# Level 64 of a triangular inverse on all four quadrants of the array, with reordered convolution taps

## What was changed

At the last level the turned inverse is kept for two heads at once, one on partitions 0 to 63 and one on 64 to 127. There are 4 transposes where there were 8, and a copy of 128x256 where there was one of 64x512. `join_y` has 4 products of 128 columns, spread over both halves of the rows, where there were 2 of 256 columns; `join_h` writes its 8 products alternately to both halves of the partitions of two banks. The second `join_h` starts after both halves of `join_w`, and the product with R starts after both parts of HT. The copy `gx` on GpSimd has a wider half. The scaled eps is computed on ScalarE, behind `square_q(1)`, and no longer on DVE. The three taps of q0 no longer stand together: `add_heads` and `add_eps` stand between them. The taps of q1, q2 and q3 are interleaved, and the last tap of q3 stands behind the first of two `silu`.

```diff
+LATER_TAPS = KV_TAPS + [("q0", 1), ("q0", 2), ("q0", 3), ("q1", 1), ("q1", 2), ("q2", 1), ("q1", 3), ("q2", 2), ("q3", 1),
+                        ("q2", 3), ("q3", 2), ("q3", 3)]
...
 # turn_h
-                            for h in range(GRP):
-                                c0 = (b * GRP + h) * HALF
-                                last = pe.transpose(bankY[0][0:HALF, c0:c0 + HALF], HF[0:HALF, b, h], ident[0:HALF, 0:HALF])
+                            for h in range(GRP // 2):
+                                c0 = (b * GRP // 2 + h) * HALF
+                                two = HF[0:HALF, b, 2 * h:2 * h + 2].rearrange("p h t -> p (h t)")
+                                last = pe.transpose(bankY[0][:, c0:c0 + HALF], two, ident[0:HALF, 0:HALF])
 # join_y
-                            n = GRP * HALF
-                            mm(bankY[1 - b][HALF:, 0:n], lhsT=g[0:HALF, b, HALF:], rhs=Hn[0:HALF, b * n:(b + 1) * n],
-                               start=True, stop=True).then_inc(gh_ready.sem, 1)
+                            for i, side in enumerate(sides):
+                                gk = g[side, b, HALF:] if i == 0 else gx[chain % 2][side, b, HALF:]
+                                last = mm(bankY[1 - i][HALF:, b * P:(b + 1) * P], lhsT=gk, rhs=Hn[side, b * P:(b + 1) * P],
+                                          start=True, stop=True)
 # join_h
-                            w_done.wait(pe, chain, 4 + b + 1)
+                            w_done.wait(pe, chain, 6)
...
-                                last = mm(bankH[b][0:HALF, h * HALF:(h + 1) * HALF], lhsT=W2[HALF:, b, h], rhs=HF[HALF:, b, h],
+                                c0 = (b * GRP + h) // 2 * HALF
+                                last = mm(bankH[h % 2][sides[h % 2], c0:c0 + HALF], lhsT=W2[HALF:, b, h], rhs=HF[HALF:, b, h],
 # product with R
-                        tts_done.wait(pe, chain, b + 1)
+                        tts_done.wait(pe, chain, 2)
 # copy_hn, ScalarE
-                        fn(Hn[0:HALF, :], bankY[0][0:HALF, :], ACT.Copy).then_inc(hn_copied.sem, 1)
+                        fn(Hn[:], bankY[0][:, 0:Hn.shape[1]], ACT.Copy).then_inc(hn_copied.sem, 1)
 # ScalarE, behind square_q(1)
+                    qss_done.wait(act, chain, 2)
+                    var_done.wait(act, last_step, 1)
+                    fn(eps8[:], qss[:].rearrange("p b h -> p (b h)"), ACT.Copy, scale=4 * EPS_O * D, bias=EPS_K * 4 * EPS_O * D)\
+                        .then_inc(eps_done.sem, 1)
 # DVE
                 if run and build is not None:
-                    taps("q0")
+                    taps(1)
                 if finish and chain >= 2:
                     add_heads(chain - 2)
+                if run and build is not None:
+                    taps(1)
                 if finish:
                     add_eps(last_step)
+                if run and build is not None:
+                    taps(1)
...
-                    taps("q1")
-                    taps("q2")
-                    taps("q3")
+                    taps(8 if run else 9)
...
                     silu(qT[bp_][:, 0:2], 2, 2, 2)
+                    taps(1)
                     silu(qT[bp_][:, 2:4], 4, 2, 3)
...
-                    ts(eps8[:], qss[:].rearrange("p b h -> p (b h)"), EPS_K, 4 * EPS_O * D, ALU.add, ALU.mult).then_inc(eps_done.sem, 1)
```

More of the change, by code:

```diff
@@ L63 @@
 FINISH = {"O0"}
+KV_TAPS = [("k", 1), ("v", 1), ("k", 2), ("v", 2), ("k", 3), ("v", 3)]
+FIRST_TAPS = KV_TAPS + [(tile, i) for tile in ("q0", "q1", "q2", "q3") for i in (1, 2, 3)]
+LATER_TAPS = KV_TAPS + [("q0", 1), ("q0", 2), ("q0", 3), ("q1", 1), ("q1", 2), ("q2", 1), ("q1", 3), ("q2", 2), ("q3", 1),
+                        ("q2", 3), ("q3", 2), ("q3", 3)]
 CHAIN = {"T0", "T1", "QK0", "QK1", "KS0", "KS1", "g0", "g1"}
@@ L160, in build_program @@
         gram = [sb(f"gram{i}", B, P) for i in range(2)]
-        gx = [sb(f"gx{i}", B, HALF) for i in range(2)]
+        gx = [sb(f"gx{i}", B, P) for i in range(2)]
         gbd = sb("gbd", B, P)
@@ L179, in build_program @@
         cum_rows = nc.dram_tensor("cum_rows", (NC, B, HKV, GRP * P), F32, kind="Internal").ap()
-        Hn = sb("Hn", B * GRP * HALF)
+        Hn = sb("Hn", B * GRP * HALF // 2)
         W0 = sb("W0", B, GRP, HALF)
@@ L558, in join_y @@
                         if lv == 2:
-                            n = GRP * HALF
-                            mm(bankY[1 - b][HALF:, 0:n], lhsT=g[0:HALF, b, HALF:], rhs=Hn[0:HALF, b * n:(b + 1) * n],
-                               start=True, stop=True).then_inc(gh_ready.sem, 1)
+                            for i, side in enumerate(sides):
+                                gk = g[side, b, HALF:] if i == 0 else gx[chain % 2][side, b, HALF:]
+                                last = mm(bankY[1 - i][HALF:, b * P:(b + 1) * P], lhsT=gk, rhs=Hn[side, b * P:(b + 1) * P],
+                                          start=True, stop=True)
+                                if b == B - 1:
+                                    last.then_inc(gh_ready.sem, 1)
                             continue
@@ L566, in join_y @@
                                 side = sides[i]
-                                gk = g[side, b, side] if i == k else gx[chain % 2][side, b]
+                                gk = g[side, b, side] if i == k else gx[chain % 2][side, b, 0:HALF]
                                 last = mm(bankY[1 - i][own, b * P // 2:(b + 1) * P // 2], lhsT=gk, rhs=turned[side, b, :, k],
@@ L1225, in emit, with taps @@
                     bp_, bj, bc = build % 2, group(build), chunk(build)
[L1227 to L1241, removed]
+                def taps(n):
+                    order = LATER_TAPS if run else FIRST_TAPS
+                    sums = [tap for tap in order if tap[1] < TAPS - 1]
+                    for _ in range(n):
+                        tile, i = order[taken[0]]
+                        taken[0] += 1
+                        m = CH.index(tile)
+                        view = conv_bank(tile, build)[:, 0:B * XW].rearrange("p (b t) -> p b t", b=B)
+                        if i == 1:
+                            tap0_done.wait(dve, build, m + 1)
+                        else:
+                            tap_sum.wait(dve, build, sums.index((tile, i - 1)) + 1)
+                        done = tap_sum if i < TAPS - 1 else taps_done
+                        stt(out=conv[:, m], in0=view[:, :, HALO - i:XW - i],
+                            scalar=w_conv[:, bj * TILES + m, TAPS - 1 - i:TAPS - i], in1=conv[:, m],
+                            op0=ALU.mult, op1=ALU.add).then_inc(done.sem, 1)
                 def silu(dst, m, n, k):
@@ L1261, in join_w @@
                         else:
-                            ts(W2[HALF:, i].rearrange("p h m -> p (h m)"), y[HALF:, 0:GRP * HALF], -1.0, None, ALU.mult)                                .then_inc(w_done.sem, 1)
+                            ts(flat(W2[HALF:])[:, i:B * GRP:2], y[HALF:, 0:B * P].rearrange("p (a m) -> p a m", m=HALF), -1.0, None, ALU.mult)                                .then_inc(w_done.sem, 1)
                 def keep_v():
@@ L1282, in substitute @@
                                 .then_inc(z_done.sem, 1)
+                taken = [0]
                 if build is not None:
-                    taps("k", "v")
+                    taps(6)
                 if run:
@@ L1337, in emit @@
                     if chain is None:
-                        taps("q0")
-                    taps("q1")
-                    taps("q2")
-                    taps("q3")
+                        taps(3)
+                    taps(8 if run else 9)
                     if chain is None:
@@ L1366, in emit @@
                         last.then_inc(r_done.sem, 1)
-                    qss_done.wait(dve, chain, 2)
-                    var_done.wait(dve, last_step, 1)
-                    ts(eps8[:], qss[:].rearrange("p b h -> p (b h)"), EPS_K, 4 * EPS_O * D, ALU.add, ALU.mult).then_inc(eps_done.sem, 1)
[L1371 to L1376, removed]
+                    ht_joined.wait(dve, chain, 6)
+                    ttf_done.wait(dve, chain, 2)
+                    for i, side in enumerate(sides):
+                        heads = slice(i, B * GRP, 2)
+                        tt(out=flat(HT[0:HALF])[:, heads, HALF:], in0=bankH[i][side, 0:B * P].rearrange("p (a m) -> p a m", m=HALF),
+                           in1=flat(DT[p][0:HALF])[:, heads, HALF:], op=ALU.mult).then_inc(tts_done.sem, 1)
                 if run and not build:
@@ L1578, in cross_gram @@
                             pool.wait_ge(ln_rs, chunk(chain - 2) + 1)
-                    nc.gpsimd.tensor_copy(gx[bp_][sides[0]], gram[bp_][sides[1], :, sides[1]]).then_inc(gx_done.sem, 1)
+                    nc.gpsimd.tensor_copy(gx[bp_][sides[0], :, 0:HALF], gram[bp_][sides[1], :, sides[1]]).then_inc(gx_done.sem, 1)
                     gx_done.wait(pool, build, 1)
-                    nc.gpsimd.tensor_copy(gx[bp_][sides[1]], gram[bp_][sides[0], :, sides[0]]).then_inc(gx_done.sem, 1)
```

(1 more changed line is left out.)

## What the kernel has to compute

```python
q, k, v = jnp.split(_causal_dwconv_silu(x @ qkv_w.T, conv_w), [H * DK, H * DK + HKV * DK], axis=-1)   # 4 taps
q = _l2norm(q) * DK ** (-0.5);  k = _l2norm(k)
def step(Sstate, inp):
    q_t, k_t, v_t, a_t, b_t = inp
    Sstate = Sstate * a_t[..., None, None]
    delta = (v_t - jnp.einsum('bhk,bhkv->bhv', k_t, Sstate)) * b_t[..., None]
    Sstate = Sstate + jnp.einsum('bhk,bhv->bhkv', k_t, delta)
    return (Sstate, jnp.einsum('bhk,bhkv->bhv', q_t, Sstate))
o = o * jax.lax.rsqrt(jnp.mean(o * o, axis=-1, keepdims=True) + EPS) * out_norm_w
return (o * jax.nn.silu(g)).reshape(B, S, H * DV) @ o_w.T
```

## The kernel as it stood

| | us |
|---|---|
| median of three runs | 656.79 (655.52 to 657.9) |
| profiled execution: own time | 654.17 |
| its span | 652.4 |
| TensorE busy (PE) | 595.6, 91% |
| VectorE busy (DVE) | 551.9, 85% |
| ScalarE busy (ACT) | 442.6, 68% |
| GpSimd busy (POOL) | 322.7, 49% |

### Its profile

One profiled execution on the slowest core, in us unless ns is written; L12 is line 12 of the kernel. 1 busy time (PEld: TensorE's weight loads), 2 busy tenths in 40 slices (PEclk: granted clock), 3 DMA queues, 4 the chain that ended last, 5 costly groups with the idle time before them and its releaser, 6 DMA issues.

```text
span 652.4 us, 15567 instructions
## 1 busy us (share of the span) xinstructions
PE 595.6 (91%) x5073; PEld 490.3 (75%) x5073; DVE 551.9 (85%) x2056; ACT 442.6 (68%) x1510; POOL 322.7 (49%) x408
## 2 busy tenths in 40 slices
PE   6667899999989999999899999998999886999996
PEld 6555768776968787769687868696878663999995
DVE  2988989999999999999999999999999975555554
ACT  3434759796867697868676978686779695462331
POOL 2536282846472728374727293737272822143332
PEclk9668999999999999999999999999999997999999
DMA  7250100030111010201110101010000220000000
GB/s 241 101 98 5 62 1 34 2 82 1 35 34 35 32 33 3 80 4 33 34 47 20 34 3 34 1 34 9 26 8 29 92 103 0 2 1 2 17 18 33
DMA packets 11951, 23.85 MB, mean 37 GB/s; under 512 B 2144, under 2 KB 5600, under 8 KB 11488
## 3 DMA queue, kind: packets, MB, share of 16 engines
q1 hardware_dynamic: 11872, 22.87, 12.1%
HBM read 21.75 MB, written 1.11 MB: 35 GB/s over the span
## 4 chain that ended last, share of the span: by engine, by line
PE 67%; DVE 14%; issue 7%; ACT 7%; POOL 3%; DMA 0%; SPq 0%; POOLq 0%; DVEq 0%; ACTq 0%
PE bank L491 8%; PE bank L726 6%; PE bank L510 6%; PE bank L808 6%; PE bank L712 5%; PE bank L740 4%; DVE conv L1239 3%; PE bank L824 3%; PE bank L733 3%; ACT bank L997 2%; PE bank L621 2%; PE bank L689 2%; PE bank L702 2%; PE bank L592 2%; PE bank L612 2%
## 5 line engine op out<-in xcount | busy, mean ns | idle before, releaser
L1239 DVE SCALAR_TENSOR_TENSOR conv<-bank,w_conv,conv 128x256 f32<-128x256 f32 x288 | 128.7, 478 | 10.6 <-ACT conv L868 5.3
L1656 POOL TENSOR_TENSOR HF<-zsub,cst 128x256 f32<-128x256 f32 x32 | 22.5, 723 | 142.2 <-DVE zsub L1281 142.2
L1277 DVE TENSOR_TENSOR zprod<-sub,zsub 128x20 f32<-128x20 f32 (+15 forms) x512 | 81.2, 199 | 0.0
L1281 DVE TENSOR_REDUCE zsub<-zprod 128x4 f32<-128x20 f32 (+15 forms) x512 | 75.3, 188 | 0.0
L491 PE MATMUL bank<-xb_hi,w_hi 128*128 128x262 f32 x192 | 64.4, 336 | 6.2 <-ACT bank L997 4.6
L868 ACT ACTIVATE conv<-bank,w_conv 128x256 f32<-128x256 f32 x96 | 43.7, 469 | 29.0 <-PE bank L491 21.5
L510 PE MATMUL bank<-wo,OT 128*128 128x256 f32 x256 | 61.6, 385 | 0.0
L1552 POOL TENSOR_TENSOR rms<-ssum,pw 128x8 f32<-128x8 f32 x16 | 26.2, 1636 | 69.8 <-DVE ssum L1215 69.8
L491 PE MATMUL bank<-xb_lo,w_hi 128*128 128x262 f32 x192 | 56.4, 294 | 0.0
L491 PE MATMUL bank<-xb_hi,w_lo 128*128 128x262 f32 x192 | 56.0, 292 | 0.0
L1590 POOL TENSOR_TENSOR sub<-coef 128x256 f32<-128x256 f32 (+1 forms) x64 | 55.6, 888 | 0.0
(11 more groups left out here) (178 smaller groups left out, 1893.3 us busy)
## 6 DMA issues: line engine op xcount, KB each, us to landing
DT<-cum_rows SPq DMA_DIRECT2D x16, 512.0 KB, 4.9
w_raw<-wqkvT SPq DMA_DIRECT2D x3, 768.0 KB, 7.4
wg_raw<-wgT SPq DMA_DIRECT2D x4, 512.0 KB, 5.6
wo<-owT SPq DMA_DIRECT2D x4, 512.0 KB, 5.0
x_res<-xtok SPq DMA_DIRECT2D x2, 512.0 KB, 6.1
ff_all<-wgateT SPq DMA_DIRECT2D x1, 1024.0 KB, 4.7
ff_all<-wupT SPq DMA_DIRECT2D x1, 1024.0 KB, 8.3
ff_all<-wdownT SPq DMA_DIRECT2D x1, 1024.0 KB, 10.2
```

Source lines behind the costliest of these rows:

```text
L1239: stt(out=conv[:, m], in0=view[:, :, HALO - i:XW - i], scalar=w_conv[:, bj * TILES + m, TAPS - 1 - i:TAPS - i], in1=conv[:, m], op0=ALU.mu ...
L1277: tt(out=zprod[:, b, :, 0:t + 1], in0=sub[:, b, :, t, 0:t + 1], in1=zsub[:, b, :, 0:t + 1], op=ALU.mult).then_inc(z_prod.sem, 1)
L1281: nc.vector.tensor_reduce(zsub[:, b, :, t + 1], zprod[:, b, :, 0:t + 1], AX.X, ALU.add)\
```

## Measured

Change in run time: +2.6%.

The changed kernel took 674.45 us (669.01 to 678.43), the kernel before 656.88. The ratio is 1.026, with a 95% interval of 1.018 to 1.035. Measured again beside one of the experiments it took 678.2 us, 1.035 times the kernel before (1.028 to 1.043). The profiled execution has a span of 676.6 us where the one before had 652.4.

A forecast was written before the change was run, and what follows sets the result against it. The prediction took PE's own list and a loop through DVE, nearly tied, to bound the kernel. To 656.8 us it added +0.5 us in some 13 steps (+6.5), less about 1 us in the last step: 662 us, range 651 to 668.

The forecast's parts named there:

- the late bank of q0: Second turn of q: third tap of q0 ends about 0.55 us later, so its bank comes free later.
- PE's list and DVE's loop are nearly tied: In the 16 steps, PE's own list and a loop through DVE nearly tie, meeting at the second turn of q.
- the products of level 64 get shorter side by side: Last level on PE: both products, about 1 us each per step, each become about 0.5 us shorter.
- interleaved taps cost DVE 0.8 us less in a step: DVE's taps: 0.41 us each interleaved against 0.50 dependent, saving some 0.8 us of DVE's time in a step.
- the missing eps: The scaled eps leaves DVE, which saves 0.2 us more of DVE's time in a step.
- the taps of q0, parted by the addition of the heads, hold up the second turn of q: Heads' addition (0.68 us) and eps precede q0's last tap, delaying the turn, ACT's squares, and q2 and q3 projections.
- the scaled W comes 1.0 us later in a step: Sum of delays on the tied path per step; shorter product and missing eps give back about half.
- The wait forecast at 0.65 us for the tanh: Behind the first silu, DVE waits some 0.65 us instead of 0.33 for the tanh after q3's last tap.
- The net delay, forecast at +0.5 us for each step: What remains of W's 1.0 us delay after about half is given back: +0.5 us in some 13 steps, +6.5 us.
- the sum: Whole kernel: 656.8 us plus 6.5 us over some 13 steps, less about 1 us in the last, giving 662.

## Looking back

### Why the prediction was wrong

The forecast was 662 us (651 to 668): slower by 5 us, because the scaled W that TensorE needs for the last product would come late. The direction was right, the size was not; the kernel took 674.45 us where it had taken 656.88.

The main cause of the measured outcome is the new place of the last tap of q3, behind the first of the two silus of q on DVE. With that one tap put back ahead of the silu the changed kernel took 651.5 us, 0.996 of the kernel before; with that tap alone moved late in the kernel before, it took 665.9 us, 1.019 of it. The tap, its tanh on ScalarE and the second silu then follow one another, and DVE stood still 10.5 us for the tanh in 15 steps, where it had been 3.0. The scaled W came later, TensorE's waits for it in front of the last product of the level grew from 7.3 to 17.3 us in all, and behind those of over 3 us in the steps that read no state its clock fell to the 1.2 GHz level. The rest of the loss appears where the late bank of q0 comes on top: with the taps of q0 together again, and the tap of q3 still late, the changed kernel took 1.018 of the kernel before.

Point by point:

- That PE's list and DVE's loop are nearly tied, and that DVE's order decides: right. With all taps of q in their old order, the rest of the change took 648.2 us, 0.991 of the kernel before.
- That the products of level 64 get shorter side by side, by 0.5 us a step each: right, and nearly so in size. The second product, W with the inverse, was busy for 13.1 us in place of 19.1, which is 0.4 us a step. The first, with the Gram matrix, has two groups of 10.8 us that run at the same time, in place of one of 17.2.
- That interleaved taps cost DVE 0.8 us less in a step, and the missing eps 0.2: mis-sized, and of no use. All taps together fell from 128.7 to 125.0 us, some 0.2 us a step; the eps had held DVE for 15.7 us in all, about 1 us a step; and the silus took 8.6 us more (29.6 to 38.2). DVE's busy time fell from 551.9 to 546.1 us, and its share of the chain that ended last rose from 14% to 26%.
- That the taps of q0, parted by the addition of the heads, hold up the second turn of q: right. TensorE's wait there grew from 0.63 to 1.13 us in a step that reads no state (the first chunk of a key head). With the taps of q0 together the kernel took 666.8 us, 1.018 of the kernel before, where the changed kernel took 1.026 and, measured again, 1.035 of it.
- That the scaled W comes 1.0 us later in a step, of which the shorter product and the missing eps give back half: mis-sized. In two steps of the same kind the W ended 14.9 us after the step's first scaled product before (354.49 less 339.63) and 16.3 us after it in the changed kernel (370.56 less 354.24), 1.5 us later. In steps that read no state it was 1.4 us later, and 2.5 where the clock had already fallen at the turn of q. The wait forecast at 0.65 us for the tanh came out as 0.70. What was missing is that the silus themselves got longer, from a mean of 935 ns to 1195. With the tap put back, two silus together took 1.52 us in a step, and the mean was 796 ns. The net delay, forecast at +0.5 us for each step, measured about +1 us in two of the four kinds of step (the four chunks of a key head) and nothing in one.
- The step that failed most: the sum had no term for TensorE's clock. It took +0.5 us for every step alike, and did not ask what a wait of 1.5 us that grows to 3.3 does to the work behind it. In a step that reads no state, TensorE stood still for 3.27 us ahead of the last product, and the granted clock in the 6 us behind it was 0.58 and then 0.50, the 1.2 GHz level. Those steps went from 32.2 to 36.6 us. With three extra products that keep TensorE busy in that wait the clock stayed at 1.00 in two of three such steps, these steps took 33.4 us, and the kernel took 665.0 us. That is 1.8% over the kernel before, where the changed kernel measured 2.6% and 3.5% and the forecast was 0.8%. So of what the sum lacked, a part of 0.8 to 1.7 points goes with the clock, and about 1 point stays with the mis-sized delay, to which the one step whose clock still fell adds.

On TensorE's clock the Trainium skill, TensorE: Matmul & The Clock Gate, section "What's actually happening", says that the throttled state is the default and that activity releases it. By that, a wait is paid a second time in the work behind it; the trace agrees, with 0.50 behind a wait of 3.27 us in one kernel and 1.00 behind the same place filled in the other. The shorter wait there in the kernel before, 1.47 us, left the clock at 1.00.

On the silus the Trainium skill, GPSIMD Engine Reference, section "Specifications", says that GpSimd shares its SBUF interfaces with VectorE and contends with instructions that have two SBUF inputs. A silu has two such inputs, a tap reads one from PSUM. The traces agree: every one of the 248 silus of q that began while a product ran on GpSimd ended 0.54 to 0.61 us after that product, so that they took between 0.68 and 1.75 us, and a single tap took 0.47 to 0.49 us whether GpSimd worked beside it or not. In the steps compared here the first silu started 0.39 us ahead of the end of such a product before and 0.76 us in the changed kernel; with the tap put back it was 0.24. No run took GpSimd's work away; what speaks for the link is that the rule held in all seven kernels.

Left open: why the steps of the third chunk lost nothing, and how much of the 3 us between the kernel with the tap of q3 back and the one with all taps of q back in order is the clock, how much the bank of q0 and how much the interleaving.

### What to carry to other kernels

Where two engines hand work to and fro, an order that saves an engine busy time can still lengthen the path: before a piece is moved behind another, ask which other engine has to work between the two. A wait on TensorE is priced by what it does to the clock as well as by its length: look in the profile for the emptiest stretches with the clock still at 1.00, and distrust what makes them emptier. Where the length of an instruction depends on what another engine is doing beside it, as that of the silus here on GpSimd's products, the duration read in the old place is no price for the new one. Two small delays in one step can cost more than their sum, so they are to be tried apart and together.

### What the runs showed of the hardware

- In the profiled step of the kernel before, a stretch of 3 us with 1.53 us of TensorE's work did not lower the clock; in the changed kernel, one with 0.53 us was followed by stretches at 0.58 and 0.50. In the kernel before with the late tap alone, one with 1.15 us was followed by one at 0.52:

```profile
324.50:327.50 3.00, 1.15 (x15) 1.15 (x16) 2.69 (x7) 1.35 (x5) 3.00 (x4) 0.91 0.00 0
327.50:330.50 3.00, 3.00 (x17) 2.88 (x17) 2.65 (x23) 1.38 (x2) 0.93 (x2) 0.52 0.20 70
```

- The fall is not the same at the same load. A stretch with 1.71 us of work went with 0.81 in the changed kernel; a stretch with 1.74 in the same place of the kernel with extra products stayed at 1.00. Nor did an emptier one bring a fall by itself: in the last step of the kernel before, 3 us held 0.66 us of work, and the clock was at 1.00 in them and in the 9 us behind them.

```profile
532.40:535.40 3.00, 0.66 (x4) 0.42 (x4) 1.17 (x2) 3.00 (x11) 1.97 (x2) 1.00 0.00 0
```

- The changed kernel's eight single times spread from 669 to 680 us, and the mean clock of these executions from 0.953 down to 0.937; the three below 672 us had 0.948 to 0.953, the five of 677 us and more 0.937 to 0.942.
- A silu on VectorE with both inputs in SBUF (128x512) took 0.68 us with GpSimd free. Beside a GpSimd product that was already running it took the rest of that product and 0.54 to 0.61 us more, up to 1.75 us. A tap (128x256, one input from PSUM) took 0.47 to 0.49 us in both cases.
- 256 matmul passes of 64x64 that write to alternate halves of the partitions kept TensorE busy for 13.1 us, and for 11.3 us in the kernel with all taps of q back in order; those that write to one half took 19.1 us.
